# A decoder layer on one core: order of scans, o rows, ropes and splits around the attention batches, and the banks of two token chunks

### What does this kernel compute?

```python
def attn(x, ...):
    h = x * rsqrt(mean(x * x, -1) + 1e-06) * norm_w
    q, k, v = heads(h, Wq), heads(h, Wk), heads(h, Wv)      # 8 heads of 64
    q, k = rope(q), rope(k)
    f, g, o = sigmoid(h @ Wbeta.T + bbeta), sigmoid(h @ Wig.T + big), sigmoid(h @ Wog.T + bog)
    # for every token t, per head:
    M = M * f_t + g_t * scale * outer(k_t, v_t)
    y_t = (q_t @ M) * o_t
    return y @ Wout.T + bout

def xattn(q, k, v):                                          # k = v = ctx
    r = 0.9 * r + k_t * v_t                                  # for every token t
    return q * r

def ffn(x, ...):                                             # 8 experts, 512 tokens each
    xn = layernorm(x) * gamma + beta
    return x + gelu(xn @ w1 + b1) @ w2 + b2

x = layernorm(x + attn(x, ...))
x = layernorm(x + xattn(x, ctx, ctx))
x = layernorm(x + ffn(x, ...))
```

### What does the change do?

The last scan of a batch moves behind the eight slots, and the scans of slots 5 and 7 become four and one. From the third batch on, the o row is made on GpSimd at the end of the body before, and stored and spread there too. In the first batch both later ropes go ahead of the first scans, scans 2 to 5 move from the end of body 0 to body 1, and scans 6 and 7 to slot 2 of body 1; the moves, loads and stores of body 0 on the DMA queue change their order. The low part of the output weights moves from four subtractions on VectorE to one on GpSimd. In the last batches the token statistics move from slots 1 and 2 to slot 4, the memory sum and norm statistics of body B from slot 1 to slot 3, and token chunks 2 and 3 use the banks v_ps and gate_ps, so that the last scores wait for chunks 0 and 1 alone. The diff below leaves out most unchanged lines.

```diff
 NG = 3 * NH
-SCANS = {3: (0, 1), 5: (2, 3, 4), 7: (5, 6, 7)}
+SCANS = {3: (0, 1), 5: (2, 3, 4, 5), 7: (6,)}
 NB = 2 * NT
...
     ident_zero, ident_made, sums_made = sem("ident_zero"), sem("ident_made"), sem("sums_made")
-    w_hi, w_lo = sem("w_hi"), sem("w_lo")
+    w_hi, w_lo, wout_lo_done = sem("w_hi"), sem("w_lo"), sem("wout_lo_done")
     sumsq_done, rms_pre, rms_done = sem("sumsq_done"), sem("rms_pre"), sem("rms_done")
...
     MOVED = 16 * 2 * NT * 2
-    W_OUT = W_GATES + 4 * KC
...
+    def token_bank(e, k):
+
+        if e.i is None and e.n == 0 and k >= 2:
+            return up_ps[k - 2]
+        return turn[k % 2]
+
     acc = [y_ps, s_ps, qk_ps[:, 0:D], qk_ps[:, D:2 * D]]
...
             def body(b):
                 if b.n == 0:
-                    load_ctx(b)
+                    load_xT(b + 2)
                     move(b, 0)
...
                     move(b, 1)
-                    load_xT(b + 2)
                     move(b, 3)
+                    store_f(b + 1)
                     load_x(b + 2)
-                    store_f(b + 1)
+                    store_o(b + 1)
+                    load_ctx(b)
+                    spread_o(b + 1)
                     spread_f(b + 1)
                     return
-                if b.within(B):
-                    store_o(b)
                 if (b + 1).within(B):
                     store_rms(b + 1)
-                if b.within(B):
-                    spread_o(b)
                 if (b + 2).within(B):
...
                     store_f(b + 1)
+                    store_o(b + 1)
                     spread_f(b + 1)
+                    spread_o(b + 1)
...
                 if b.n == 0:
-                    act.wait_ge(w_lo, W_OUT)
+                    act.wait_ge(wout_lo_done, 1)
                 act.activation(ctx_hi, c_sb[b.odd][:], ACT.Copy).then_inc(ctx_hi_done, 1)
...
                     if b.n == 1 and c == 0:
                         square_ctx(b - 1)
-                    if (b - 2).within(B) and b.n <= B and c == 0:
+                    if (b - 2).within(B) and b.n <= B and c == (2 if b.n == B else 0):
                         scale_x2(b - 2)
...
             def token_high(e, k):
...
                 act.wait_ge(xn_turned, e.after(KC, k + 1))
-                act.activation(turn[k % 2][:], turn[k % 2][:], ACT.Identity, bias=beta_sb[:, k:k + 1],
+                bank = token_bank(e, k)
+                act.activation(bank[:], bank[:], ACT.Identity, bias=beta_sb[:, k:k + 1],
                                scale=gamma_sb[:, k:k + 1]).then_inc(xnT_done, 1)
                 act.wait_ge(xnT_done, e.after(KC, k + 1))
-                act.activation(xnT_hi[e.odd][:, k, :], turn[k % 2][:], ACT.Copy).then_inc(xnT_hi_done, 1)
+                act.activation(xnT_hi[e.odd][:, k, :], bank[:], ACT.Copy).then_inc(xnT_hi_done, 1)
...
+            def out_weights_low():
+                pool.wait_ge(w_hi, 5 * KC)
+                pool.tensor_tensor(wout_lo[:], wout_raw[:], wout_hi[:].bitcast(F32), ALU.subtract).then_inc(wout_lo_done, 1)
+
             def o_row(b):
...
                 if b.n == 0:
...
                     rotate(b, 0)
-                if b.within(B) and b.n >= 2:
-                    o_row(b)
                 if (b + 1).within(B):
...
                     if b.n >= 1:
                         x_low(b + 1)
+                if b.n == B:
+                    split_w2(Step(0), 0)
                 if (b - 2).within(B):
                     norm_scale(b - 2)
-                if b.n == B:
-                    split_w2(Step(0), 0)
                 if b.n == 1:
...
                     context_low(b - 1)
-                if b.within(B) and b.n >= 1:
-                    rotate(b, 0)
                 if b.n == 0:
...
                 if b.within(B) and b.n >= 1:
+                    rotate(b, 0)
                     rotate(b, 1)
...
                 if b.n == 0:
...
                     residual(b)
+                    out_weights_low()
                 if (b + 1).within(B) and b.n >= 1:
+                    o_row(b + 1)
                     residual(b + 1)
...
             def weights_low(n, ks=range(KC)):
                 for k in ks:
-                    dve.wait_ge(w_hi, KC + (2, 1, 0, 3)[n] * KC + k + 1)
-                    if n < 3:
-                        cols = slice(n * D, (n + 1) * D)
-                        dve.scalar_tensor_tensor(out=wqkv_lo[:, k, cols], in0=w_raw[n][:, k, :], scalar=normw[:, k:k + 1],
-                                                 in1=wqkv_hi[:, k, cols].bitcast(F32), op0=ALU.mult,
-                                                 op1=ALU.subtract).then_inc(w_lo, 1)
-                    else:
-                        dve.tensor_tensor(wout_lo[:, k, :], wout_raw[:, k, :], wout_hi[:, k, :].bitcast(F32),
-                                          ALU.subtract).then_inc(w_lo, 1)
+                    dve.wait_ge(w_hi, KC + (2, 1, 0)[n] * KC + k + 1)
+                    cols = slice(n * D, (n + 1) * D)
+                    dve.scalar_tensor_tensor(out=wqkv_lo[:, k, cols], in0=w_raw[n][:, k, :], scalar=normw[:, k:k + 1],
+                                             in1=wqkv_hi[:, k, cols].bitcast(F32), op0=ALU.mult,
+                                             op1=ALU.subtract).then_inc(w_lo, 1)
...
                 for n in range(NH):
-                    if (b - 2).within(B) and b.n <= B and n == (b.n == B):
+                    if (b - 2).within(B) and b.n <= B and n == (3 if b.n == B else 0):
                         add_memory(b - 2)
...
                     if b.n == 1 and n == 0:
-                        scan(b - 1, 6)
-                        scan(b - 1, 7)
-                    if b.n == 1 and n == 0:
                         o_row(b)
+                        for m in range(2, 6):
+                            scan(b - 1, m)
                     if b.n == 0 and n == 2:
...
                         gate_v(b, 0)
+                    if b.n == 1 and n == 2:
+                        scan(b - 1, 6)
+                        scan(b - 1, 7)
                     if (b - 1).within(B) and b.n != B and n in (3, 5, 7):
...
                     if b.n == B and n == 7:
                         split_hidden(Step(0), 0)
-                    if b.n == B - 1 and n == 1:
-                        token_stats(range(0, NM - 1))
-                    if b.n == B - 1 and n == 2:
-                        token_stats(range(NM - 1, NM))
                     if b.n == B - 1 and n == 4:
+                        token_stats()
                         token_means()
...
                     if b.n == 0 and n == 3:
                         gate_v(b, 1)
-                        weights_low(3)
                         rope_parts(b, 2)
+                        rope_parts(b, 3)
                         clear_f(b)
...
                         scan(b, 1)
-                        rope_parts(b, 3)
-                    if b.within(B) and n == 3 and b.n != 0:
+                    if b.n == 1 and n == 3:
+                        rope_parts(b, 0)
+                        rope_parts(b, 1)
+                    if b.n == 1 and n == 4:
+                        clear_f(b)
+                        scan(b, 0)
+                        scan(b, 1)
+                    if b.within(B) and n == 3 and b.n >= 2:
                         rope_parts(b, 0)
                         clear_f(b)
-                    if b.within(B) and n in (5, 7) and b.n != 0:
+                    if b.within(B) and (n == 5 and b.n >= 2 or n == 7 and b.n != 0):
                         rope_parts(b, n // 2 - 1)
-                    if b.within(B) and b.n != 0:
+                    if b.within(B) and (b.n >= 2 or b.n == 1 and n >= 5):
                         for m in SCANS.get(n, ()):
...
                     sum_gates(b + 1)
+                if b.within(B) and b.n != 0:
+                    scan(b, NH - 1)
                 if b.n == B:
...
                     norm_stats(b - 1, 0)
-                if b.n == 0:
-                    for m in range(2, 6):
-                        scan(b, m)
-
-
-            def token_stats(ms):
+
+
+            def token_stats():
                 dve.wait_ge(x2_in, 16)
-                for m in ms:
+                for m in range(NM):
                     dve.bn_stats(e_stats[0][:, m, :], x2[:, m, :]).then_inc(e_stats_done[0], 1)
...
             def token_low(e, k):
                 dve.wait_ge(xnT_hi_done, e.after(KC, k + 1))
-                dve.tensor_tensor(xnT_lo[e.odd][:, k, :], turn[k % 2][:], xnT_hi[e.odd][:, k, :].bitcast(F32), ALU.subtract)\
+                dve.tensor_tensor(xnT_lo[e.odd][:, k, :], token_bank(e, k)[:], xnT_hi[e.odd][:, k, :].bitcast(F32), ALU.subtract)\
                     .then_inc(xnT_lo_done, 1)
...
                 if c == 0 and b.n == B - 1 and b.i is None:
-                    pe.wait_ge(xnT_lo_done, KC)
+                    pe.wait_ge(xnT_lo_done, 2)
                 if c == 0 and b.n >= 1:
...
             def project_out(b):
```

(16 more changed lines are left out.)

### Where does the old version spend its time?

How to read it: one execution, slowest core, us unless ns; L and a number is a source line. 1 busy time by engine, 2 the same in 40 slices (tenths; PEclk the granted TensorE clock), 3 DMA queues, 4 the chain that set the end, 5 groups by cost and what they waited for, 6 DMA issues and landing times.

```text
span 1310.9 us, 19484 instructions
## 1 busy us (share of the span) xinstructions
PE 1273.4 (97%) x6850; PEld 1033.8 (79%) x6850; DVE 737.8 (56%) x1273; ACT 462.3 (35%) x629; POOL 749.6 (57%) x518
## 2 busy tenths in 40 slices
PE   8899999999999999899999999999999999999998
PEld 7677887888887778668888888888788888888886
DVE  6868888888888888762343343343333423433324
ACT  5222333333222322262533534443334335334330
POOL 4566666766666666548437547375284385374561
PEclk9899999999999999899999999999999999999999
DMA  8544555555555444545307115135044062071220
GB/s 289 148 122 139 152 151 153 153 155 152 155 152 149 126 142 118 167 139 190 123 0 264 64 50 216 64 114 206 13 152 177 0 247 82 1 264 65 83 78 33
DMA packets 132613, 172.08 MB, mean 131 GB/s; under 512 B 13693, under 2 KB 75981, under 8 KB 132557
## 3 DMA queue, kind: packets, MB, share of 16 engines
q1 hardware_dynamic: 132556, 171.30, 40.5%
HBM read 137.44 MB, written 17.05 MB: 118 GB/s over the span
## 4 chain that ended last, share of the span: by engine, by line
PE 56%; DVE 2%; issue 1%; POOL 0%; ACT 0%; POOLq 0%; DVEq 0%
PE v_ps L86 5%; PE qk_ps L88 5%; PE v_ps L88 5%; PE qk_ps L87 4%; PE qk_ps L86 4%; PE v_ps L87 4%; PE gate_ps L87 4%; PE gate_ps L88 4%; PE gate_ps L86 4%; PE s_ps L86 2%; PE s_ps L88 2%; PE s_ps L87 2%; PE y_ps L86 2%; PE y_ps L87 2%; PE y_ps L88 2%; PE turn L1450 1%
## 5 line engine op out<-in xcount | busy, mean ns | idle before, releaser
L928 POOL TENSOR_TENSOR w_lo<-w_raw,w_hi 128x2048 fp32r<-128x2048 f32 x31 | 143.4, 4626 | 72.8 <-ACT w_hi L702 72.8
L920 POOL TENSOR_TENSOR w_lo<-w_raw,w_hi 128x2048 fp32r<-128x2048 f32 x32 | 147.9, 4620 | 10.6 <-ACT w_hi L712 10.6
L86 PE MATMUL qk_ps<-xT_parts,wqkv_hi 128*128 128x256 f32 x512 | 150.6, 294 | 0.9 <-DVE wqkv_lo L966 0.8
L1199 DVE CAST hid_hi<-gate_ps 128x512 fp32r<-128x512 f32 x62 | 42.9, 692 | 190.9 <-ACT gate_ps L735 184.6
L1010 DVE TENSOR_TENSOR_SCAN decays<-f_all,diag 128x384 f32<-128x384 f32 x128 | 149.0, 1213 | 0.6
L88 PE MATMUL qk_ps<-xT_parts,wqkv_lo 128*128 128x256 f32 x512 | 145.6, 284 | 0.0
L87 PE MATMUL qk_ps<-xT_parts,wqkv_hi 128*128 128x256 f32 x512 | 145.2, 284 | 0.0
L1199 DVE CAST hid_hi<-v_ps 128x512 fp32r<-128x512 f32 x62 | 42.9, 692 | 176.2 <-ACT v_ps L735 176.2
L892 POOL TENSOR_TENSOR rstd_b<-mean_var_b,ln_eps_b 128x4 f32<-128x4 f32 x15 | 3.7, 245 | 215.4 <-DVE mean_var_b L1184 215.4
L837 POOL TENSOR_TENSOR rot<-rot 128x256 f32<-128x256 f32 x64 | 65.3, 1021 | 81.0 <-DVE rot L1037 80.8
L735 ACT ACTIVATE gate_ps<-gate_ps,b_cols 128x512 f32<-128x512 f32 x64 | 42.2, 659 | 192.7 <-PE gate_ps L88 192.7
(11 more groups left out here) (218 smaller groups left out, 3185.5 us busy)
## 6 DMA issues: line engine op xcount, KB each, us to landing
w_raw<-in_w SPq DMA_DIRECT2D x64, 1024.0 KB, 7.4
f_all<-f_dram SPq DMA_DIRECT2D x16, 1024.0 KB, 4.8
qkT<-rot SPq DMA_DIRECT2D x256, 64.0 KB, 2.0
xT_raw<-in_xT SPq DMA_DIRECT2D x16, 512.0 KB, 10.6
x_both<-in_x SPq DMA_DIRECT2D x16, 512.0 KB, 9.8
f_all<-f_dram SPq DMA_DIRECT2D x16, 512.0 KB, 5.9
c_both<-in_ctx_in SPq DMA_DIRECT2D x16, 512.0 KB, 11.2
x_dram<-res SPq DMA_DIRECT2D x16, 512.0 KB, 11.9
```

The lines of the kernel that those rows point to most:

```text
L86: eng.matmul(out, lhs_hi, rhs_hi, start=first, stop=False)
L920: pool.tensor_tensor(w2_lo[s % 2][:], w2_raw[s % 2][:], w2_hi[s % 2][:].bitcast(F32), ALU.subtract)\
L928: pool.tensor_tensor(w1_lo[s % 2][:], w1_raw[s % 2][:], w1_hi[s % 2][:].bitcast(F32), ALU.subtract)\
L1199: dve.tensor_copy(high, up_ps[c % 2][:]).then_inc(hid_hi_done, 1)
```

### What were the times without the change?

| what | value |
|---|---|
| median of three runs | 1307.37 us (1307.25 to 1307.8) |
| profiled execution, its own time | 1312.74 us |
| span of the profile | 1310.9 us |
| TensorE matmul, busy | 1273.4 us (97%) |
| VectorE, busy | 737.8 us (56%) |
| GpSimd, busy | 749.6 us (57%) |
| ScalarE, busy | 462.3 us (35%) |
| mean granted TensorE clock | 0.99 |
| scans of the decay tables, L1010 | 128 of 1213 ns |

### What did the forecast say?

TensorE was taken to bound the kernel, busy 1273.4 of 1310.9 us. Gains of 7.5 + 5 + 4 + 1 = 17.5 us were to take 1307.4 us to about 1290 us, range 1283 to 1302.

### Faster or slower?

Change in run time: -0.3%.

| | before | changed |
|---|---|---|
| median of 20 executions each | 1309.85 us | 1305.95 us |
| lowest to highest | 1301.75 to 1315.88 us | 1301.37 to 1309.39 us |
| profiled execution | 1312.74 us, span 1310.9 us | 1301.37 us, span 1299.6 us |

The changed kernel is faster by 0.3%: the ratio is 0.997, with a 95% interval of 0.9955 to 0.9984, or 3.9 us between the medians. The two profiled executions are 11.4 us apart, because the one of the kernel before lies 2.9 us above its median and the one of the changed kernel is the fastest of its 20. A second profile of each kernel, given further down, shows how much of a difference comes again.

What follows compares the result with a forecast made beforehand.

Steps and rivals of the forecast that it cites:

- start: First batches: waits of 2.0 us for rotated qkT, 3.9 us for probs, 3.4 us of clock; part returns, 4 us gained.
- waits for yT_lo: Seven places, 9.0 us of TensorE waits; last scan now stands behind the subtraction and gate sums, about 5 us gained.
- token statistics: Last attention batch: statistics moved to slot 4 end the wait for the token load; about 7.5 of 7.9 us back.
- token chunks and last scores: Two token chunks in other banks and the shorter wait of the last scores give about 1 us.
- The clock term: Last attention batch: granted clock 0.87 over 20 us, 2.6 us of clock, added to the 5.3 us wait for v.
- The strongest way to the other side: Four scans before slot 6's weighing: scores wait 1.2 us in 14 batches, 17 us; about 1312 us; slower 0.06.

### Why was the prediction wrong in size and right in direction?

The forecast was 17.5 us less, as the sum of four terms; the median fell by 3.9 us. The main cause is that two stretches, counted as gains of 5 us together, brought new waits of TensorE for VectorE: 8.3 and 10.8 us for weighed scores and 2.8 us for v in body 1, and 3.6 us in body 16, with a reduced clock behind it. Over the whole span TensorE's idle time fell only from 37.5 to 30.3 us, and from 37.3 to 33.8 us in the second pair of profiles.

The parts, in us gained. The start reaches to the last matmul of the memory product of body 2, and the later parts go from there to the same matmul of later bodies; the measured column has the means of two profiles of each kernel:

| part | forecast | measured |
|---|---|---|
| start | 4 | 2.3 |
| waits for yT_lo, measured in the twelve middle bodies | 5 | 7.8 |
| token statistics, body 15 | 7.5 | 4.0 |
| token chunks and last scores, body 16 | 1 | -5.2 |
| behind body 16 | none | 0.8 |
| which executions were profiled | none | -5.8 |
| sum | 17.5 | 3.9 |

**Chunks in other banks and the shorter wait of the last scores, forecast 1 us: minus 5.2 us, the step that failed most.** The wait of 1.56 us ahead of the first scores of that body did go, but one of 1.60 us came one slot later. The term left out what the change does in the same body to the memory sum and to GpSimd's order. The low part of w2, 4.6 us on GpSimd, now starts just ahead of VectorE's memory sum, whose two operations take 5.48 us instead of 1.41 us, and TensorE waits 3.59 us for the weighing behind them, where it waited 0.38 us. Body 16 grew from 17.4 us to 22.5 and 22.7 us: about 2.6 us of it are idle time of TensorE, and 2.5 to 2.7 us are longer busy time at a granted clock of 0.85 instead of 1.00. With GpSimd's order alone put back the sum took 1.41 us again, the 3.59 us wait fell to 0.53 us, the clock was 1.00 and body 16 took 19.5 us; no gain of total time could be measured for that, 1305.03 against 1305.16 us. The Trainium skill, SBUF — State Buffer, section "SBUF: two separate sides", says that VectorE and GpSimd share a port pair as an exclusive lock: of a VectorE operation with two SBUF inputs and a GpSimd operation that reads SBUF, the one that starts first keeps it for the whole instruction, and the other stands. The trace agrees: GpSimd ran from 553.02 to 557.61 us, and the memory sum ended 1.2 us after that.

**The start, forecast 4 us: 2.3 us, between nothing and 4.6 us.** It said that part of the removed waits would return, through the context load on ScalarE. In the profiles of the kernel before TensorE waited 11.8 and 11.1 us there for yT_lo, weighed scores and the rotated qkT; those waits went, and 11.1 and 13.8 us came. Of these 2.8 us are for v, which VectorE gates behind the four scans that moved into body 1; with six scans there the wait was 4.5 us. The larger part comes from the spread of batch 1's forget gates, twice over. First, the change moves scans 6 and 7 of batch 0 to slot 2, and the spread, which waits for them, is issued about 4 us later; the two scans also took 3.92 and 5.21 us in the two profiles, where they took 1.79 us before, while GpSimd ran operations of 2.4 to 3.1 us. The prediction counted a scan as 1.2 us wherever it stands. No run changed GpSimd's order alone there, so how much of the delay this makes is not shown. Second, the change leaves the store of an rms column, 256 elements of 4 bytes, directly behind the spread, where the o store had stood between. The spread then takes 11.8 us from issue to landing instead of 6.5 us. With that store, and the loads behind it, held until the spread had landed, it took 6.4 us and the kernel 1301.25 us against 1313.43 us for the kernel before on the same chip, a ratio of 0.9919 (0.9893 to 0.9946); with the loads alone held it took 12.7 us. With the two scans put right behind the scans moved into body 1, so that the spread was issued at 47.4 us, the kernel took 1300.47 us, 4.7 us less than the changed kernel.

**Token statistics, forecast 7.5 us: about 4 us.** The mechanism was right: the wait of 7.4 us for the load and TensorE's wait of 5.3 us for v are gone. But body 15 fell only from 42.4 and 41.7 us to 37.6 and 38.5 us, because all statistics and the four scans now stand between two weighings. VectorE's timeline in that body of the changed kernel, with TensorE's wait as its last line:

```profile
525.31 0.99 DVE L1051 TENSOR_TENSOR probs<-turn,decays 128x384 f32<-128x384 f32 x2
...
526.23 2.46 DVE L1174 BATCH_NORM_STATS2 stats_b<-x_both 128x6 f32<-128x512 f32 x4
...
530.52 4.49 DVE L1015 TENSOR_TENSOR_SCAN decays<-f_all,diag 128x384 f32<-128x384 f32 x4
...
534.93 0.99 DVE L1051 TENSOR_TENSOR probs<-turn,decays 128x384 f32<-128x384 f32 x2
...
536.07 0.65 PE L1372 MATMUL s_ps<-probs,v 128*64 128x256 f32 x4 [1.89 <-DVE probs L1051]
```

From one weighing to the next are 9.6 us, and TensorE waits 1.89 us, and 2.3 us in the second profile. The clock term was too large as well. The forecast added 2.6 us of reduced clock to the wait of 5.3 us, but the clock of the kernel before was already down from 534.6 us on, while TensorE still waited until 537.3 us, so part of it was counted twice. And the clock of that stretch rose only from 0.87 to 0.93, as it fell again behind the new wait. TensorE's idle time in body 15 fell by 4.0 and 2.6 us, and its busy time, in which the clock shows, by 0.9 and 0.6 us.

**The waits for yT_lo, forecast 5 us: 5.4 to 10.1 us in the middle bodies alone.** Right in mechanism. Twelve middle bodies took 402.0 and 406.8 us before and 396.6 us in both profiles of the changed kernel, with no wait of TensorE left in them. The number is not a hit like for like: of the 9.0 us of such waits in the first profile 4.9 us lay in bodies 1 and 2, which the start contains, and only 3.6 us in the middle bodies (6.2 us in the second profile). What is won beyond them shows as busy time of TensorE, whose weight loads waited 6.5 and 9.7 us for the same tile. The strongest way to the other side, 1.2 us of wait in each of 14 batches from four scans in a row, did not come in the middle bodies; a wait of that kind shows once, in body 15, where the statistics stand in the same gap.

**What is left of the distance.** The parts of the two pairs of profiles sum to 9.7 us, and the median fell by 3.9 us. The rest lies in which executions were profiled: those of the kernel before took 1312.74 and 1313.05 us, about 3 us above its median of 1309.85 us, and those of the changed kernel 1301.37 and 1304.99 us, with a mean 2.8 us below its median of 1305.95 us. How the waits for yT_lo are spread over executions was not measured. The forecast shared this fault: it read its terms from one execution of 1312.74 us and took them from another's 1307.4 us. The total itself is known only roughly: in a second comparison, on another chip, the changed kernel was 2.7 us faster, with a ratio of 0.9986 (0.997 to 1.0003).

### What carries over to other kernels?

A wait that is taken away in an in-order engine is worth what stands behind it: before counting it, list what now lies between two steps that the bottleneck needs, and what each of them waits for. When a DMA moves in a queue, look at its new neighbours, above all at small stores directly behind a transfer that something waits for. When an operation moves on GpSimd or on VectorE, look at what the other one does at that moment, and price it from a row where the two overlap. A new wait of TensorE costs more than its length where the clock falls behind it, as it did here in body 16. Take the size of an expected gain from more than one execution, when their times differ by as much as the gain.

### What did the runs show of the hardware?

Two stores of 128 elements of 4 bytes, 1 KB in all, were issued 0.6 us behind the second, 512 KB DMA of a spread, in the kernel in which the loads behind them were held. Eleven of that DMA's 16 parts were in at 60.97 us, 5.1 us after the first store was issued; the other five came one by one until 67.5 us, up to 6.5 us later. The DMA engines moved hardly any data from 62 to 67 us. The parts of the two stores came in between 61.0 and 68.1 us. With the stores held until the spread had landed, all 16 parts were in 6.0 us after the DMA's issue, instead of 12.3 us. In the kernel before the same stores were issued 2.1 us behind that DMA, with another store between, and the spread was not late. What in the stores holds the parts back stays open.

Two VectorE operations that read two tensors in SBUF took 1.41 us alone and 5.48 us beside one GpSimd operation of 4.6 us that began 0.3 us earlier, and the GpSimd operation itself took its usual 4.6 us. Two scans of the decay tables took 1.79 us in the kernel before and 3.92 us beside a GpSimd operation of 3.06 us that began in the same 0.1 us; the 15 GpSimd operations of that line took 2.4 us on average.

In the changed kernel the granted clock was 1.00 from 541 to 561 us, fell to 0.50 at about 561 us, when TensorE had stood for most of 3.59 us, and was 1.00 again from 568 us; with that wait cut to 0.53 us it stayed at 1.00 there. In the kernel with the rms store held, behind a wait of 3.65 us, it was at 0.50 only from 561.3 to 564.7 us, and body 16 took 21.4 us instead of 22.5 and 22.7 us.
